# The end of a one-core megakernel: score loads and a store issued earlier, and a last stage in another order, with part of its work on POOL

**Profiler page.** The page is one execution under the profiler, slowest core; times in us unless marked ns, Lnnn a source line. Parts: engine busy times, 40 slices in busy tenths (PEclk is TensorE's granted clock), DMA queues, the critical chain, the costliest instruction groups (busy, mean ns, idle before and its releaser), DMA issues. The chain is left out here.

```text
span 3589.6 us, 45496 instructions
## 1 busy us (share of the span) xinstructions
PE 3061.1 (85%) x14516; PEld 2406.8 (67%) x14516; DVE 2569.3 (72%) x5236; ACT 1992.2 (55%) x5712; POOL 2437.2 (68%) x2116
## 2 busy tenths in 40 slices
PE   5999999998748899867999999999999999998000
PEld 4777777776646677655777777777777777777000
DVE  6999998886736665534567777877778777777477
ACT  4778778775334555534555555555555555554034
POOL 4657657654287858857777777777777777776473
PEclk9999999999669999988999999999999999999555
DMA  3000000011121211112122322323232232331433
GB/s 107 18 15 30 30 15 30 29 30 36 70 70 41 51 45 34 28 25 77 46 66 84 89 61 78 94 63 87 86 84 71 77 85 60 89 86 38 156 111 80
DMA packets 157938, 221.86 MB, mean 62 GB/s; under 512 B 92195, under 2 KB 124386, under 8 KB 149666
## 3 DMA queue, kind: packets, MB, share of 16 engines
q10 hardware_dynamic: 23184, 121.65, 9.5%
q1 hardware_dynamic: 81042, 78.22, 7.0%
q0 software_dynamic: 53504, 19.60, 4.6%
HBM read 128.27 MB, written 72.63 MB: 56 GB/s over the span
## 5 line engine op out<-in xcount | busy, mean ns | idle before, releaser
L1554 POOL DMA_INDIRECT gathered<-scratch_node_src,gather_index x1280 | 1253.7, 979 | 405.5 <-issue 389.8
L1616 PE MATMUL rows_ps<-table_plane,window_hot 128*128 128x512 f32 x6144 | 1485.4, 400 | 29.5 <-ACT quarter_rows L1721 22.2
L1616 PEld LDWEIGHTS rows_ps<-table_plane,window_hot 128*128 128x128 f32 x6144 | 1152.1, 189 | 357.8 <-issue 62.4
L449 PE MATMUL conv_out<-conv_in,w_conv 128*128 128x512 f32 x3600 | 872.3, 405 | 64.5 <-DVE conv_in L209 39.2
L449 PEld LDWEIGHTS conv_out<-conv_in,w_conv 128*128 128x128 f32 x3600 | 684.5, 190 | 251.4 <-issue 66.8
L1668 ACT ACTIVATE near_squared<-source_rows,window_rows 128x256 f32<-128x256 f32 x768 | 348.6, 502 | 458.2 <-PE rows_ps L1616 457.8
L1802 DVE TENSOR_SCALAR window_hot<-source_rows,window_rows 128x256 fp32r<-128x256 f32 x768 | 250.9, 368 | 300.9 <-PE rows_ps L1616 299.5
L1817 DVE COPY_PREDICATED rows_ps<-window_bits,rows_ps 128x512 f32<-128x512 int32 (+1 forms) x768 | 427.4, 557 | 17.9 <-PE rows_ps L1616 4.7
L278 DVE TENSOR_TENSOR keys<-keys 128x1024 f32<-128x1024 f32 x232 | 350.0, 1549 | 39.4 <-DMA keys<-keys 36.5
L623 POOL TENSOR_TENSOR stat<-stat,minus_half 128x8 f32<-128x8 f32 x64 | 132.0, 2062 | 333.4 <-ACT stat L542 333.4
L1671 ACT ACTIVATE window_hot<-near_squared,one_column 128x512 fp32r<-128x512 f32 x384 | 277.6, 723 | 12.5
(11 more groups left out here) (342 smaller groups left out, 4292.2 us busy)
## 6 DMA issues: line engine op xcount, KB each, us to landing
source_rows<-scratch_src_rows ACTq DMA_DIRECT2D x32, 1536.0 KB, 7.7
scratch_edge_state<-state ACTq DMA_DIRECT2D x32, 768.0 KB
gathered<-scratch_node_src,gather_index POOLq DMA_INDIRECT x1280
scratch_expert_out<-expert_out ACTq DMA_DIRECT2D x16, 1024.0 KB, 3.9
ring<-gathered SPq DMA_DIRECT2D x32, 400.0 KB
x_raw<-in_x_dram ACTq DMA_DIRECT2D x16, 768.0 KB, 4.0
scratch_res<-normed ACTq DMA_DIRECT2D x16, 512.0 KB, 2.6
res_group<-scratch_res SPq DMA_DIRECT2D x16, 512.0 KB
```

Source lines behind the costliest of these rows:

```text
L449: m = nc.tensor.matmul(out[:, bank, :].rearrange("p (b j) -> p b j", j=J), wt(a), src[par][:, b, :, dd, kh:kh + J], start=(i == 0 and q == ...
L1554: pool.indirect_dma_start(stage[par][:, f, :], None, d["node_src"], off(ap=idx[par][:, f:f + 1], axis=0))\
L1616: m = mm(gps[b % 2][:, t, :], pick_hot[b % 2][:, k, 128 * t:128 * t + 128], planes[plane][:, k, :, :].rearrange("p h c -> p (h c)"), start ...
```

**Timings so far.**

| | before |
|---|---|
| median of 3 runs | 3591.81 us |
| time of the profiled execution | 3591.55 us |
| span of the profiled execution | 3589.6 us |
| busy: PE, DVE, ACT, POOL | 3061.1, 2569.3, 1992.2, 2437.2 us |
| chain that ended last, shares by engine | POOL 3%, DVE 2%, ACT 1%, issue 1% |
| last matmul group of the edge loop begins | 3299.41 us |
| first gather of the last stage begins | 3363.42 us |

**Computes.**

```python
e = leaky_relu(a_src[src] + a_dst[dst], negative_slope=0.2)
e_max = segment_max(e, dst); ee = exp(e - e_max[dst]); denom = segment_sum(ee, dst)
agg = segment_sum(h[src] * (ee / (denom[dst] + 1e-16))[:, :, None], dst).reshape(M, 16) + b_gat
scores = _layernorm(agg, ln_gamma, ln_beta).reshape(M, HEADS, NUM_EXPERTS).mean(1)
topk_s, topk_i = top_k(scores, 2); w = softmax(topk_s, axis=-1)
out = sum over the four experts ei of  where(topk_i == ei, w, 0).sum(-1) * (gelu(x @ W1[ei] + b1[ei]) @ W2[ei] + b2[ei])
```

**Patch.** Three edits in the tail of `graph`, all in ACT's stream: both `starts` are issued ahead of the last `evacuate`; `store_y(G - 1)` comes right behind it; the wait for `y_out` goes to the end of the stream. Three edits in `mix_experts`: the additions of the groups that ACT weighted in chunk q - 1 stand behind the gates and full mixes of chunk q, for q = 1 to 3; those of chunk 3 (groups 12 and 13) are done by POOL, behind all its gathers; and group 15 is weighted half by ACT (4 samples, 16 activations) and half by POOL (one multiplication of 1024 elements).

```diff
-            evacuate(SLOTS - 1)
             for s in range(CHUNKS - 2, CHUNKS):
                 starts(s, s % 2)
+            evacuate(SLOTS - 1)
+            store_y(G - 1)
+            for s in range(CHUNKS - 2, CHUNKS):
                 weigh(s, s % 2)
                 keep_max(s, s % 2)
                 store(s, s % 2)
-            store_y(G - 1)
-            act.wait_ge(S("y_out"), 16 * G)
             act.wait_ge(S("join_x"), 1)
             act.activation(js[:, 4:6, :], js[:, 2:4, :], ACT.Exp).then_inc(S("join_e"), 1)
             act.wait_ge(S("row_x"), 2)
             act.activation(jr[:, 3:5, :], jr[:, 1:3, :], ACT.Exp).then_inc(S("row_e"), 1)
+            act.wait_ge(S("y_out"), 16 * G)
...
+        shared_group = by_act[-1][0]
+        by_pool = by_act[-2]
...
-                sp.wait_ge(S(f"mixed{g}"), 4)
+                sp.wait_ge(S(f"mixed{g}"), 5 if g == shared_group else 4)
...
-            def mix(g, weighted=False):
+            def mix(g, weights=0):
                 b, done = group(g), S(f"mixed{g}")
-                if weighted:
-                    dve.wait_ge(done, 1)
-                else:
+                if weights == 0:
                     v.tensor_tensor(y[:, b], y[:, b], top[:, b, :].unsqueeze(3).broadcast_to([128, GB, EXPERTS, LAT]), ALU.mult).then_inc(done, 1)
-                    dve.wait_ge(done, 1)
+                n0 = max(weights, 1)
+                dve.wait_ge(done, n0)
...
             for q, b in enumerate(chunks):
-                if q:
-                    for g in by_act[q - 1]:
-                        mix(g, weighted=True)
                 gates(q, b)
...
                 for g in range(b.start // GB, by_act[q][0]):
                     mix(g)
-            for g in by_act[-1]:
-                mix(g, weighted=True)
+                if q and q < len(chunks) - 1:
+                    for g in by_act[q - 1]:
+                        mix(g, weights=1)
+            mix(shared_group, weights=2)
...
-                    for sample in range(g * GB, (g + 1) * GB):
+                    for sample in range(g * GB, g * GB + (GB // 2 if g == shared_group else GB)):
...
+            tt = nc.gpsimd.tensor_tensor
+            for q in (len(chunks) - 2,):
+                pool.wait_ge(S(f"h_in{q}"), 16)
+                for g in by_pool:
+                    b, done = group(g), S(f"mixed{g}")
+                    pool.wait_ge(done, 1)
+                    tt(y[:, b, 0:2], y[:, b, 0:2], y[:, b, 2:4], ALU.add).then_inc(done, 1)
+                    pool.wait_ge(done, 2)
+                    tt(y[:, b, 0], y[:, b, 0], y[:, b, 1], ALU.add).then_inc(done, 1)
+                    pool.wait_ge(done, 3)
+                    tt(h[:, b, :], h[:, b, :], y[:, b, 0], ALU.add).then_inc(done, 1)
+            pool.wait_ge(S("mix_weights"), len(chunks))
+            pool.wait_ge(S(f"y_in{len(chunks) - 1}"), 16)
+            rest = slice(shared_group * GB + GB // 2, (shared_group + 1) * GB)
+            tt(y[:, rest], y[:, rest], top[:, rest, :].unsqueeze(3).broadcast_to([128, GB // 2, EXPERTS, LAT]), ALU.mult).then_inc(S(f"mixed{shared_group}"), 1)
```

More of the change, by code:

```diff
@@ L2053, in rsqrt @@
                     ready()
-            def mix(g, weighted=False):
+            def mix(g, weights=0):
                 b, done = group(g), S(f"mixed{g}")
-                if weighted:
-                    dve.wait_ge(done, 1)
-                else:
+                if weights == 0:
                     v.tensor_tensor(y[:, b], y[:, b], top[:, b, :].unsqueeze(3).broadcast_to([128, GB, EXPERTS, LAT]), ALU.mult).then_inc(done, 1)
-                    dve.wait_ge(done, 1)
+                n0 = max(weights, 1)
+                dve.wait_ge(done, n0)
                 v.tensor_tensor(y[:, b, 0:2], y[:, b, 0:2], y[:, b, 2:4], ALU.add).then_inc(done, 1)
-                dve.wait_ge(done, 2)
+                dve.wait_ge(done, n0 + 1)
                 v.tensor_tensor(y[:, b, 0], y[:, b, 0], y[:, b, 1], ALU.add).then_inc(done, 1)
-                dve.wait_ge(done, 3)
+                dve.wait_ge(done, n0 + 2)
                 v.tensor_tensor(h[:, b, :], h[:, b, :], y[:, b, 0], ALU.add).then_inc(done, 1)
```

**Estimate beforehand.** Behind the last edge-loop matmuls the order is serial: DVE's waits in graph's tail, then DVE and ACT alternating in mix_experts. -5.15 - 10.30 + 5.0 + 2.2 - 0.4 = -8.65 from 3591.55, plus 0.26: 3583 us, range 3575 to 3589.

**Outcome.** Change in run time: -0.32%.

The changed kernel takes 3578.93 us (median of 8 runs, 3575.46 to 3582.7) against 3589.47 us of the kernel before (8 runs): the ratio is 0.9968, with a 95% interval from 0.9959 to 0.9977. That is 10.5 us or 0.32% faster. The forecast was 3583 us, 8.65 us less than the profiled execution before; the time lies in its range, 3575 to 3589. Of the 4.1 us between 3583 and 3578.93, 2.3 come from the kernel before, whose median over 8 runs is that much under the 3591.81 us of three runs that the forecast started from; the rest is in the sum. The profiled execution took 3580.5 us with a span of 3578.6 us, 11.05 and 11.0 us less than its counterpart.

The account below looks back on a forecast made before the run.

Parts of the forecast that it names:

- Part A: Tail of graph: earlier loads and expert store bring the copy behind the end row forward, -5.15 us (ends -3.9 and -7.3).
- The scan's wait: Tail of graph: DVE's wait for the score load before the scan of chunk 31 goes, gain 3.88 us.
- the low end of A (-7.3): Tail of graph: the row's store lands sooner with no 1 MB store sharing the queue; DVE's own chain decides, -7.3 us.
- The order on DVE: mix_experts: the new order of gates and mixes saves 10.30 us if POOL's work is free; gates of chunk 3 -3.25.
- the new wait for the 64th weighting: mix_experts, chunk 4: the exponential queues behind ACT's 64 weightings, so DVE waits 3.97 us.
- POOL shuts DVE out: mix_experts: POOL's work blocks DVE, costing 5.0 us for groups 12 and 13 and 2.2 us for the multiplication.
- POOL's time less 0.13 us an instruction: mix_experts: DVE loses POOL's time less 0.13 us per instruction; two groups 9.0 us, 3.97 of it covered.
- The pace of the gathers: mix_experts: two weighted mixes leave the time before chunk 2's gathers land, so gathers run faster, -0.4 us (ends 0 and -1).
- The tail: End of mix_experts, gates to group 15's additions: -3.00 us from ACT weighing half, +2.2 us from POOL's multiplication blocking DVE.
- POOL's work is not free: Denies the rival that POOL's work in mix_experts is free for DVE: -15.85 us, 3576 us, chance 0.14.
- the gain is not eaten: Denies the rival of whole blocking in mix_experts and only the scan's wait gained in graph: -6.0, 3586 us, chance 0.25.
- POOL is not the bound: Denies the rival that POOL's and DVE's additions in mix_experts stretch each other: 20 us blocking, 3596 us, chance 0.07.

Follow-up runs that it names:

- loads_only: The kernel before with only the two score loads moved ahead of the last evacuation: 38.64 us from the last picks to the end-row copy, 4.06 less.
- store_only: The kernel before with only the expert store moved ahead and its wait behind the exponentials: 43.62 us from last picks to end-row copy, 0.92 more.
- no_pool_adds: The whole change without POOL's six additions for groups 12 and 13 (outputs not computed): 3574.55 us, ratio 0.9957.
- a_only: The kernel before with only the edits in the tail of graph: 3587.98 us against 3592.82, ratio 0.9989.
- exps_behind: The reordered version with ACT's first exponentials of chunks 3 and 4 behind both weightings: 220.09 us from first gather to end, 7.53 more.
- the reordered ones: The change with POOL only gathering, DVE's additions and ACT's exponentials reordered: 3571.71 us, ratio 0.9951; and that plus one small POOL addition, ending 4.79 us after DVE.
- adds_on_dve: The whole change with the additions of groups 12 and 13 on DVE instead of POOL, behind the mix of group 14: ratio 0.997.
- store_first: The whole change with the expert store ahead of the two score loads, all ahead of the last evacuation: 37.20 us from last picks to end-row copy.

**Why the prediction was right.**

- **Part A**, -5.15 forecast, -5.52 measured. The scan's wait went (-3.88 forecast, -4.06 measured alone), and the end row became the next wait, as said. Mis-sized was its landing: 2.4 us behind its issue in place of 3.0. Against that the fetch was issued 4.30 us behind the last state store, 3.93 before: the state store did not land sooner without the expert store beside it, so the low end of A (-7.3) had no ground. (Without the expert store's move, in `loads_only`, it is 3.94; with it, in `store_only`, 4.32.)
- **The order on DVE**: the gates of chunk 3 begin 3.27 us earlier behind the gathers of chunk 2 (3.25 forecast), ACT's weightings follow, and the new wait for the 64th weighting is at the place named: 3.97 us forecast, 4.22 seen in `no_pool_adds`, where nothing covers it. In the change itself it does not show as a wait (0.37 us ahead of L2097), since POOL's additions of group 12 hold DVE back until then. The list of signs expected it in the changed profile, though the prediction's own sum has the blocking outlast it; it also put the last additions 8 us behind the gates where its sum gives 7.9 - 0.8 = 7.1, and 6.58 was measured.
- **POOL shuts DVE out**, in the places named. The step was right and its size too large: 5.0 us forecast for groups 12 and 13, 4.16 measured; 2.2 for the multiplication, 1.57 measured (2.80 - 1.23). The term that failed was "POOL's time less 0.13 us an instruction". Group 13's three additions take 4.98 us and cost 3.98. Of the 1.0 us between, 0.35 pass before DVE could go on at all (POOL begins at 3547.39, L2097 at 3547.74, behind the exponential). In the rest DVE gets one instruction in between two of POOL's: L2097, L2098 and L2099 take 1.84, 1.06 and 1.06 us more than in `no_pool_adds`, beside additions of 2.34, 1.32 and 1.32. And the multiplication, which reads one operand repeated over 64 elements, seems to need less than the 2.34 us of an addition: DVE's multiplication, begun first, ends at 3568.04, and POOL's record at 3569.81, 1.77 us later. That it waited for DVE until then is inferred from the two records. A POOL instruction of 128x512 with a repeated operand takes 1.04 us in the kernel before (L1191), with two full ones 1.28. Group 12 was covered as said. The Trainium skill (SBUF — State Buffer, "Who interferes with whom") has VectorE with two SBUF inputs contend with a GpSimd instruction that reads SBUF, and gives the shared ports to the one that issues first for its whole instruction, while the other blocks. The trace agrees: L2067, issued while POOL's addition of 1024 elements ran, took 2.72 us for 0.69, 2.03 of them blocked, and came free some 0.15 us before POOL's record ended.
- **The pace of the gathers**, -0.4 forecast, -1.03 measured. This was the weakest term, an average where the place decides. (c) is 119.6 to 120.1 us in the seven kernels that do the additions of groups 5 and 6 ahead of these gathers' end (before, `a_only`, `loads_only`, `store_only`, `exps_behind`, the reordered ones), and 118.2 to 118.7 in the seven that do them later. Single gathers show the same. In the kernel before, DVE does the additions of group 6 from 3474.46 to 3477.14 us, and the two gathers beside them take 1.47 and 1.15 us; the same one in the change, with no addition beside it, takes 0.95:

```profile
3475.03 1.47 POOL L2190 DMA_INDIRECT segment_rows<-scratch_edge_state,end_index  x1 [0.30 <-issue]
3476.80 1.15 POOL L2190 DMA_INDIRECT segment_rows<-scratch_edge_state,end_index  x1 [0.30 <-issue]
...
3468.60 0.95 POOL L2191 DMA_INDIRECT segment_rows<-scratch_edge_state,end_index  x1 [0.31 <-issue]
```

The Trainium skill (SBUF — State Buffer, "Who interferes with whom") holds `tensor_tensor` harmless for descriptor generation; here the gathers beside it take longer, and the measurement decides.
- **The tail**, -0.8 forecast with the blocking, -1.41 measured, all of it the smaller blocking.
- **Missing in the sum**: +0.65 us behind the last instruction. I had taken the end of the run as unchanged ("the one that ends the run is group 15's in both"); the DRAIN behind POOL's multiplication ends it now.
- The profiled pair also has -0.50 us ahead of all edits, which is scatter. Without it the sum of the terms is -10.50 for -8.65.

The rivals: POOL's work is not free (`no_pool_adds`), the gain is not eaten, and POOL is not the bound. The sum is 1.85 us short of the stretches: the over-sized blocking (1.5 us), the pace (0.6) and part A (0.4) all made it too small, and the forgotten end (0.65) took a part of that back. That the last one has the other sign is luck; without it the forecast would have missed by 2.5 us.

**What to carry to other kernels.**

Where engines work in order, ask for each short result that somebody waits for (here a 0.3 us exponential) what stands ahead of it in its queue; putting it between two blocks of bulk work was worth 7.1 us, more than all the bulk work that was moved to another engine. Handing DVE's elementwise work to POOL brought little beside a busy DVE: 5.17 us moved brought 0.3 us, and what POOL did while DVE would have waited anyway (group 12) cost next to nothing. Before handing an engine late work, look at what the barrier behind it waits for. And a local change of a few microseconds is measured best between two fixed instructions of the trace, which repeat to some tenths of a microsecond where whole runs scatter by several.

**What was not expected of the hardware.**

POOL's last instruction of the last stage, computation or gather, is followed by 8.6 us in which POOL is in the DRAIN of the barrier: 8.56 to 8.57 us in all fourteen kernels, for a multiplication of 128x1024, an addition of 128x16 and a gather. The run ends 0.2 us behind it where it is the last to arrive (8.75 to 8.80 us from POOL's record, six kernels). Where the record ended 13.3 us ahead of the end of the span (`adds_on_dve`), it cost nothing.

The barriers inside the program have it too, with another length. In the kernel before:

```profile
L684 POOLq DRAIN  x1: 8958/8958/8958, 1607.6 to 1607.6; - x1
...
L1438 POOLq DRAIN  x1: 3478/3478/3478, 3357.9 to 3357.9; - x1
```

At both, POOL is the last to arrive: behind the attention SP has arrived by 1612.2 us and POOL's DRAIN ends at 1616.6, and behind `graph` all others have arrived by 3355.3 and it ends at 3361.3, 4.8 us after POOL's last DMA issue (3356.53). The DRAIN behind the first stage, whose last POOL instruction is a small addition, takes 0.66 us and ends 0.4 us after it. So the 8.6 us are not a constant of POOL's DRAIN, and what sets its length was not tried; an earlier last instruction on POOL at the two inner barriers is the next thing to try in this kernel.

A 1 MB store (3.9 us from issue to landing, median of the sixteen) issued just ahead of a small load in one queue made that load 2.4 us late (`store_only`), and DVE waited for nothing where both left 3.7 us earlier (`store_first`). Whether it is the place in the queue that delays the load, or only that both are under way at the same time, was not told apart.
